# Moving the third region's clears past the first layer joint, reordering the second joint and the tail, and fewer products of zeros

**Profile.** One profiled execution on the slowest core, in us unless ns is written; L12 is line 12 of the kernel. 1 busy time (PEld: TensorE's weight loads), 2 busy tenths in 40 slices (PEclk: granted clock), 3 DMA queues, 4 the chain that ended last, 5 costly groups with the idle time before them and its releaser, 6 DMA issues.

```text
span 945.6 us, 15927 instructions
## 1 busy us (share of the span) xinstructions
PE 701.6 (74%) x3934; PEld 493.1 (52%) x3934; DVE 653.0 (69%) x2311; ACT 507.7 (54%) x1334; POOL 671.6 (71%) x710
## 2 busy tenths in 40 slices
PE   4477667677687987589776766756768878888995
PEld 1366455454565665475553544544556646554553
DVE  7876666778978868535866768678886434345886
ACT  9379898988878653474543367342442111133222
POOL 6677777777777777737777777777777777717771
PEclk9985787899989997889977678885798777799998
DMA  6122222222222223611211542222222222219951
GB/s 184 49 52 53 59 59 59 54 63 59 60 65 63 65 70 90 212 43 50 54 51 54 177 116 58 57 56 58 58 62 67 62 59 62 62 32 242 248 132 50
DMA packets 79594, 76.32 MB, mean 81 GB/s; under 512 B 45243, under 2 KB 67438, under 8 KB 79502
## 3 DMA queue, kind: packets, MB, share of 16 engines
q0 software_dynamic: 23552, 48.31, 19.8%
q1 hardware_dynamic: 55662, 26.53, 11.2%
q10 hardware_dynamic: 288, 0.40, 0.1%
HBM read 61.29 MB, written 13.90 MB: 80 GB/s over the span
## 4 chain that ended last, share of the span: by engine, by line
PE 33%; DVE 20%; ACT 18%; issue 12%; POOL 9%; DMA 3%; DVEq 3%; ACTq 0%; POOLq 0%
POOL msg L473 8%; DVE counts L892 7%; PE ps L1200 6%; ACT away L515 5%; PE ps L1376 5%; ACT hot_src L518 5%; PE ps L1282 4%; ACT scratch L524 4%; DVE sel L754 3%; PE ps L1205 3%; DVEq L830 3%; PE ps L1216 3%; DVE hot_dst L855 2%; DMA msg<-h_rows,src_i 2%; PE ps L1280 2%
## 5 line engine op out<-in xcount | busy, mean ns | idle before, releaser
L473 POOL DMA_INDIRECT msg<-h_rows,src_i x323 | 306.7, 950 | 113.6 <-issue 90.5
L473 POOL DMA_INDIRECT msg<-in_x_rows,src_i x323 | 307.2, 951 | 103.9 <-issue 91.4
L1200 PE MATMUL ps<-sel,msg 128*128 128x96 f32 x1292 | 286.9, 314 | 35.9 <-DMA msg<-h_rows,src_i 24.4
L1200 PEld LDWEIGHTS ps<-sel,msg 128*128 128x128 f32 x1292 | 239.6, 231 | 103.8 <-issue 79.9
L892 DVE TENSOR_TENSOR counts<-ps,counts 128x300 f32 (+16 forms) x368 | 175.8, 478 | 110.9 <-issue 58.4
L754 DVE TENSOR_SCALAR sel<-iota,key,w 128x96 f32<-128x96 f32 x646 | 211.9, 353 | 18.4 <-PE ps L1200 5.2
L1205 PE MATMUL ps<-zeros 128*128 128x256 bf16 x646 | 203.6, 315 | 8.8 <-issue 6.5
L515 ACT ACTIVATE away<-iota,srcmod 128x128 f16<-128x128 f16 x407 | 162.5, 399 | 78.9 <-PE ps L1216 46.3
L1216 PE MATMUL ps<-hot_dst,hot_src 128*128 128x300 bf16 (+16 forms) x339 | 112.9, 333 | 59.8 <-DVE counts L892 51.7
L518 ACT ACTIVATE hot_src<-away 128x128 bf16<-128x128 f16 x407 | 125.9, 309 | 12.9
L855 DVE TENSOR_SCALAR hot_dst<-iota,ckey 128x300 bf16<-128x300 f16 (+16 forms) x339 | 109.5, 323 | 0.4
(11 more groups left out here) (175 smaller groups left out, 647.3 us busy)
## 6 DMA issues: line engine op xcount, KB each, us to landing
counts_dram<-counts SPq DMA_DIRECT2D x2, 4000.0 KB, 16.1
counts<-counts_dram SPq DMA_DIRECT2D x10, 800.0 KB, 9.6
msg<-in_x_rows,src_i POOLq DMA_INDIRECT x323, 2.5
msg<-h_rows,src_i POOLq DMA_INDIRECT x323, 2.5
y_rows<-hot_all SPq DMA_DIRECT2D x25, 96.5 KB
nodes_t<-in_x SPq DMA_DIRECT2D x25, 64.0 KB
h_rows<-h_nm SPq DMA_DIRECT2D x25, 64.0 KB
out_y<-h_nm SPq DMA_DIRECT2D x24, 64.0 KB
```

The source lines that it names most:

```text
L473: pool.indirect_dma_start(msg[:, step % MSGS, :], None, rows, bass.IndirectOffsetOnAxis(src_i[:, t:t + 1], 0))\
L1200: T.matmul(ps[:, bass.ds(column, COLS)], msg[:, step % MSGS, :], sel[:, step % SELS, :], start=False, stop=False, skip_group_check=True).t ...
```

**Old kernel.**

| what | value |
| --- | --- |
| time, median of 3 runs | 948.06 us (946.63 to 949.17) |
| the profiled execution | 947.38 us, span 945.6 us |
| TensorE, VectorE, ScalarE, GpSimd busy | 701.6, 653.0, 507.7, 671.6 us |
| products of zeros in the steps (L1205) | 646, 203.6 us busy |
| clears of the counts (L498) | 40, mean 1615 ns |
| granted clock, 50 to 100, 400 to 430, 430 to 450 us | 0.62, 0.89, 1.00 |
| chain of waits at 863.67 us | 8.08 us of DMA, a gather from `y_rows`, and TensorE's L1376 after it until 929 us |

**Computes.**

```python
def _rgcn_conv(x, src, dst, edge_type, edge_weight, W, root, bias):
    xj = x[src]                                   # 50,000 edges, 128 features
    m = jnp.zeros((xj.shape[0], W.shape[2]))
    for r in range(4):
        m = m + (edge_type == r)[:, None] * (xj @ W[r])
    m = m * edge_weight[:, None]
    return jax.ops.segment_sum(m, dst, num_segments=x.shape[0]) + x @ root + bias

# x: (3125, 128); the edges are sorted by dst
h = relu(_rgcn_conv(x, ..., W1, root1, b1))
x = _layernorm(x + _rgcn_conv(h, ..., W2, root2, b2))
msg = concatenate([x[src], x[dst]], axis=-1)
agg = segment_sum(msg @ W + b, dst)
out = _layernorm(x + sigmoid(agg) + softplus(x))
```

**Modification.** The clears of region 2 start four steps after the first joint at the earliest. The products of zeros are left out in steps that have a count or weights job. At the second joint the last chunk is turned and multiplied in bank 3, beside the chunk ahead of it in bank 5, and the parts of the third layer that run between these are cut otherwise. The last group of five chunks becomes a group of three and one of two, and the very last store is issued from ScalarE's queue.

```diff
+GROUPS3 = [(0, 5), (5, 5), (10, 5), (15, 5), (20, 3), (23, 2)]
...
-EARLY3 = {TILES: [(0, 0, 6)], TILES + 2: [(0, 6, 12)], TILES + 3: [(0, 12, 16)], TILES + 5: [(0, 16, LATE_BLOCKS)],
-          TILES + 7: [(1, 0, 6)], TILES + 8: [(1, 6, 12)], TILES + 9: [(1, 12, LATE_BLOCKS)]}
+EARLY3 = {TILES: [(0, 0, 6)], TILES + 3: [(0, 6, 13)], TILES + 7: [(0, 13, 15)], TILES + 8: [(0, 15, LATE_BLOCKS), (1, 0, 10)],
+          TILES + 9: [(1, 10, LATE_BLOCKS)]}
...
-        CLEAR_AT[COUNT_STEPS[END[k - 2] - 1] + 16 + CLEAR_EVERY * n] = k, n
+        CLEAR_AT[max(COUNT_STEPS[END[k - 2] - 1] + 16, GAP + 4) + CLEAR_EVERY * n] = k, n
...
-        YV = bank(5)[:, P:P + 2 * FEAT]
+        def turn_of(c):
+            return bank(3 if c == BLOCKS - 1 else 5)[:, 0:P]
+        def yv_of(c):
+            return bank(3 if c == BLOCKS - 1 else 5)[:, P:P + 2 * FEAT]
...
-            for n in range(stored, BLOCKS):
+            for n in range(stored, BLOCKS - 1):
                 store_chunk(n)
...
-                            if layer == 1 and t == CLOSE[j] + 8 + n:
+                            if layer == 1 and t == CLOSE[j] + 8:
                                 turned(c)
...
-                if n % GROUP3 == GROUP3 - 1:
-                    lo = n - GROUP3 + 1
+                for lo in [lo for lo, many in GROUPS3 if lo + many == n + 1]:
                     act.wait_ge(s_stat2, n + 1)
...
+            c = END3[BLOCKS - 1]
+            live = min(P, N_NODES - c * P)
+            act.wait_ge(s_fin, BLOCKS)
+            act.dma_start(out[c * P:c * P + live, :], h_nm[0:live, c, :]).then_inc(s_out, 16)
...
                 dve.wait_ge(s_high, c + 1)
+                dve.wait_ge(s_y, c + 1)
...
                 pe.wait_ge(s_x2, c + 1)
-                if c:
+                if c < BLOCKS - 1:
                     pe.wait_ge(s_y, c + 1)
-                T.transpose(TURN, h_nm[:, c, :], ident[:, :]).then_inc(s_x2turn, 1)
+                T.transpose(turn_of(c), h_nm[:, c, :], ident[:, :]).then_inc(s_x2turn, 1)
...
-                    keep_busy(next(j for j in range(BANKS) if t < CLOSE[j]))
+                    if step not in JOB_AT:
+                        keep_busy(next(j for j in range(BANKS) if t < CLOSE[j]))
...
-                        if layer == 1 and t == CLOSE[j] + 7 + n:
+                        if layer == 1 and t == CLOSE[j] + 7:
                             turn_x2(c)
-                        if layer == 1 and t == CLOSE[j] + 8 + n:
+                        if layer == 1 and t == CLOSE[j] + 8:
                             source_and_destination(c)
```

More of the change, by code:

```diff
@@ L210 @@
     for n in range(CLEAR_PARTS):
-        CLEAR_AT[COUNT_STEPS[END[k - 2] - 1] + 16 + CLEAR_EVERY * n] = k, n
-    assert COUNT_STEPS[END[k - 2] - 1] + 16 + CLEAR_EVERY * (CLEAR_PARTS - 1) + 2 < COUNT_STEPS[FIRST[k]]
+        CLEAR_AT[max(COUNT_STEPS[END[k - 2] - 1] + 16, GAP + 4) + CLEAR_EVERY * n] = k, n
+    assert max(CLEAR_AT) + 2 < COUNT_STEPS[FIRST[k]]
 assert len(CLEAR_AT) == CLEAR_PARTS * (REGIONS - 1)
@@ L562, in turned @@
                     act.wait_ge(s_yv, c - 1)
-                S.copy(x2_t[:, c % 2, :], TURN).then_inc(s_x2t, 1)
+                S.copy(x2_t[:, c % 2, :], turn_of(c)).then_inc(s_x2t, 1)
             def first_part(c):
                 act.wait_ge(s_yv, c + 1)
-                S.copy(v_nm[:, c, :], YV[:, FEAT:2 * FEAT])
-                S.copy(yall[:, c, 0:FEAT], YV[:, 0:FEAT]).then_inc(s_high, 1)
+                S.copy(v_nm[:, c, :], yv_of(c)[:, FEAT:2 * FEAT])
+                S.copy(yall[:, c, 0:FEAT], yv_of(c)[:, 0:FEAT]).then_inc(s_high, 1)
             act.wait_ge(s_hot_keys, 1)
@@ L933, in split @@
                 dve.wait_ge(s_high, c + 1)
+                dve.wait_ge(s_y, c + 1)
                 high, middle, low = (yall[:, c, n * FEAT:(n + 1) * FEAT] for n in range(3))
-                link(V.tensor_tensor(rest[:, :], YV[:, 0:FEAT], high, ALU.subtract))
+                link(V.tensor_tensor(rest[:, :], yv_of(c)[:, 0:FEAT], high, ALU.subtract))
                 link(V.tensor_copy(middle, rest[:, :]))
@@ L1110, in normalize_group @@
             def normalize_group(g):
-                lo = GROUP3 * g
+                lo, many = GROUPS3[g]
                 dve.wait_ge(s_std2, g + 1)
-                link(V.reciprocal(rstd[:, lo:lo + GROUP3], rstd[:, lo:lo + GROUP3]))
-                for n in range(lo, lo + GROUP3):
+                link(V.reciprocal(rstd[:, lo:lo + many], rstd[:, lo:lo + many]))
+                for n in range(lo, lo + many):
                     c = END3[n]
@@ L1124, in ended @@
                     finish(n - 1)
-                if n > GROUP3 and n % GROUP3 == 1:
-                    normalize_group(n // GROUP3 - 1)
+                for g in [g for g, (lo, many) in enumerate(GROUPS3) if lo + many == n - 1]:
+                    normalize_group(g)
             dve.wait_ge(s_cmm, len(JOB_LIST))
@@ L1298, in turn_x2 @@
                 pe.wait_ge(s_x2, c + 1)
-                if c:
+                if c < BLOCKS - 1:
                     pe.wait_ge(s_y, c + 1)
-                T.transpose(TURN, h_nm[:, c, :], ident[:, :]).then_inc(s_x2turn, 1)
+                T.transpose(turn_of(c), h_nm[:, c, :], ident[:, :]).then_inc(s_x2turn, 1)
             def source_and_destination(c):
                 pe.wait_ge(s_x2t, c + 1)
-                T.matmul(YV, x2_t[:, c % 2, :], wtb[:, :, :].rearrange("p a f -> p (a f)"), start=True, stop=False)
-                T.matmul(YV[:, FEAT:2 * FEAT], ones3[:, :], bias3[:, 2, :], start=False, stop=True)\
+                T.matmul(yv_of(c), x2_t[:, c % 2, :], wtb[:, :, :].rearrange("p a f -> p (a f)"), start=True, stop=False)
+                T.matmul(yv_of(c)[:, FEAT:2 * FEAT], ones3[:, :], bias3[:, 2, :], start=False, stop=True)\
                     .then_inc(s_yv, 1)
```

**Effect.** The edit hardly moved the run time (+0.29%).

The changed kernel takes 950.14 us (median of 20 runs) against 947.45 us for the kernel before (20 runs): the ratio is 1.0029, 95% interval 1.0019 to 1.0039. It is slower by a little under 3 us.

| stage | before, us | after, us | difference |
| --- | --- | --- | --- |
| start to the end of the first layer's last gather | 411.59 | 414.94 | +3.35 |
| first joint | 15.44 | 16.46 | +1.02 |
| second layer's gathers | 404.88 | 405.10 | +0.22 |
| second joint | 19.27 | 16.23 | -3.04 |
| last layer's first gather to the last product's end | 83.96 | 83.56 | -0.40 |

What follows compares the result with a forecast made beforehand. The prediction took GpSimd's gathers to bound both edge layers. 948 us less 6 for the clears and 3 for the second joint, with the zeros at nothing and the tail even, gave 939 us, range 934 to 944.5.

Steps and rivals of the forecast that it cites:

- leaving out the products of zeros: In both edge layers: 203.6 us of products of zeros lie off the path, so leaving most out buys nothing by itself.
- strongest rival: First joint: TensorE enters at half clock, products over `hot_all` about 19 us more, time near 951 us; chance of slower 0.05.
- The clears of the count buffers at the first joint: First joint: moving the ten clears brings most of a 6.7 us difference in the last bank's copy, taken as 6 us.
- The second joint: Second joint: overlapping the last two chunks ends the last store some 3.5 us earlier; about 3 us reach the end.
- The tail: Tail: the split group's additional table switches and its shorter last group and store come out even, up to 0.5 us worse.

**Why the prediction was wrong.**

The forecast was 939 us, 8 to 9 us faster; the measured ratio is 1.0029 (1.0019 to 1.0039), slower. The direction was lost on one step and half of the size on another.

**The main cause: leaving out the products of zeros was said to buy and cost nothing, since GpSimd's gathers bound the first two layers. It costs some 6 us.** (Each ratio here is against runs of the kernel before made beside the run that it is given for.) With the zeros back in every step and the rest of the change kept, the kernel takes 944.96 us, 0.9964 of the kernel before (0.995 to 0.9978), against 1.0029 with them left out. With only the zeros left out and nothing else changed it takes 954.79 us, 1.0047 (1.0023 to 1.0071), so some 4.5 us more. The step that failed put this term at nothing: nearly all idle times of GpSimd are its own issue gaps, so TensorE's products of zeros lie beside them, off the path. The reading was true of the time before, and it said nothing of how little room was left. The ring that the gathers fill has 24 places, and every fourth gather waits until at most 20 tiles are open. Counting gathers started less tiles whose product has started, the kernel before had 16 and 17 open tiles at the 240th and the 310th gather of the first layer, the changed one 20 at both. TensorE's granted clock from 180 to 300 us was 0.96 with the zeros and 0.84 without, a mix of its levels of 2.4 and 1.2 GHz, and it finished 95 tiles there in place of 100. The same tile product takes 314 ns in the mean before and 343 ns after, with less work around it. So three gathers waited 0.64, 1.03 and 2.06 us longer than usual for a free place, and the last gather ended 3.35 us later. In the trace with all zeros back it ended 3.06 us earlier than in the changed kernel, and GpSimd's wait between the two layers, the first joint, was 14.15 in place of 16.46 us.

The Trainium skill, "TensorE: Matmul & The Clock Gate", section "HAM oscillation — how this bites in real kernels", says that work in short bursts with waits between them lets the clock fall, so that the next burst starts slow. The trace agrees where TensorE stands long: after an idle time of 8.21 us that ends at 397.70 us in the changed kernel, its granted clock is 0.50 from 396 to 404 us. From 60 to 300 us none of its idle times is that long. There the runs show that the clock is lower without the zeros and back with them, but not whether the section's reason holds.

The prediction had named a lower clock as its strongest rival, but placed it at the first joint, where the products over the dense table for the 25 chunks would have been slow. They ran at a granted clock of 1.00 there. That its 951 us lies so close to the measured 950.14 us is luck, since the time was lost elsewhere. The loss came from the job steps (those with a count or weights job) ahead of the joint: with the zeros put back in the first layer alone the kernel took 943.09 us (0.9956), within the intervals as fast as with all of them. With them back only from tile step 200 of that layer, at 257 us, it took 948.88 us (1.0), so the steps before it are about half of the loss. The backlog shows where: at the 140th gather (181 us) 19 tiles were open with the zeros and without, at the 200th 14 in the kernel before and 18 in the changed one.

**The clears of the count buffers at the first joint were sized at 6 us and bring 1.8 us.** The prediction took the 9.7 us from the last gather's end to the last bank's copy, took off the 3.0 us of the same step at the second joint (behind the second layer), and gave nearly all of the difference to the clears in ScalarE's queue. With the clears moved and nothing else changed, the kernel takes 0.9981 of before (0.9971 to 0.999). In the whole change no clear is left there, and the copy came 10.7 us behind the last gather. What stands there is TensorE's backlog: 15 tiles were open at the last gather before, and 20 after. The comparison with the second joint failed on that, where only 3 were open. Over all traces the first joint follows this number: with the clears moved it was 8.56 us at 3 open tiles, 10.77 and 10.99 us at 9, 14.15 us at 15, 14.69 us at 16 and 16.46 us at 20; with the clears in place it was 15.44 us at 15 and 18.02 us at 20. At the same backlog the clears are worth 1.3 and 1.6 us in it, close to what the timed runs gave. In the second layer, where they went, they cost little: its gathers took 404.88 us before, 405.10 us after the whole change and 405.78 us with the clears moved alone.

A good part of that backlog goes back to one wait, at 382 to 391 us in the kernel before. There VectorE stood 8.74 us while sixteen offsets were loaded into its registers (one load of 7.6 us, beside the 4 MB store of counts), and TensorE stood with it. The changed kernel has the same wait of 9.13 us, TensorE idle for 8.21 us of it, and a granted clock of 0.50 for the 8 us behind it, from 396 to 404 us. With the clears moved and that store issued only behind the first layer, the load was 3.7 us, 3 tiles were open at the last gather in place of 9 with the clears moved alone, the first joint was 8.56 us and the time 941.09 us, 0.9933 of before (0.992 to 0.9947). The store's other traffic moved with it, so how much of this gain is the load's stays open.

**The second joint was right.** Doing the last two chunks side by side was to end the last store 3.5 us earlier and to bring some 3 us. From the last normalized rows to the last part of `y` it takes 3.7 in place of 7.2 us. GpSimd's wait there fell from 19.27 to 16.23 us, and the last layer's products after it took no longer (83.96 and 83.56 us). In the traces with this part of the change it was 16.1 to 16.2 us three times and 18.41 us once, against 19.0 to 20.8 us in those without. No run has this part alone.

**The tail cost more than the half microsecond allowed.** Splitting the last group of five adds a switch from sigmoid to square root and back between the last chunks. From the last product's end to the end of the span it is 11.9 to 12.0 us in the four traces with the split and 10.4 to 10.8 us in the four without, so some 1.4 us. Some 0.85 us pass until the last normalization (7.03 us before, 7.89 us after), the rest behind it, where the very last store now goes from ScalarE's queue; no run parts the two. The Trainium skill, "ScalarE: Activation LUTs", section "What ACT_TABLE_LOAD costs", gives 1283 ns for the load, as the trace shows it (1.28 us). The drain of about 1380 ns that it adds to each switch doesn't show here: the sigmoid starts 0.01 us behind its load (938.85 and 1.28, then 940.14 us).

The sum from the runs: the clears 1.8 us off, the second joint and the tail together 1.6 us off (0.9964 against 0.9981), the zeros 6.2 us on. That is 2.8 us more, and 2.7 us were measured (0.29% of 947.45). It closes by construction, since these are steps between the same ratios. The 1.6 us is a difference of two ratios that are each known to some 0.1%, so it is uncertain by about its own size. It agrees with the traces, 3.0 us off in the second joint and 1.4 us on in the tail. The zeros' cost measured by itself, 4.5 us (2.2 to 6.7), would give 1.1 us more.

**What to carry to other kernels.**

An engine that is "off the path" is so only as long as its backlog fits its buffer: read how full the ring runs, not only whether anybody waits today. Work that computes nothing can still hold TensorE's clock, so price its removal at the clock of the stretch without it. Before a delay is put down to the instruction that stands in front of it, look how much work was already waiting there, and where that began.

**What the runs showed of the hardware that was not expected.**

A load of sixteen values into VectorE's registers took 3.6 us, and 6.7 to 8.0 us when it fell beside the 4 MB store of counts. VectorE executes nothing meanwhile. With that store moved the load took 3.7 us, and the one that then fell beside the moved store took 6.2 us. The load that began at 545.4 us in the kernel before, in the last 4 us of the other 4 MB store, took 5.2 us. In these traces TensorE's granted clock stood at half for 7 to 14 us once it had idled behind such a load, just when the backlog was to be worked off.
